# First normalization finished in groups of up to four chunks, eta loaded second, and a new order of work on four engines

### What does this kernel compute?

```python
v = einsum('bsd,ed->bse', xn, Wkv[d:]) + bkv[d:]      # xn = layernorm(x)
scale = 2.0 / (b * d)
def step(W, inp):                                     # 256 steps, one after the other
    xt, vt = inp
    y = xt @ W.T
    gW = scale * ((y - vt).T @ xt)
    return W - eta * gW, y
x = x + layernorm(ys)
# second block, on xn3 = layernorm(x); weights are integers / 127, HIDDEN = 384
h = silu(xn3 @ wg.T) * (xn3 @ wu.T)
x = x + layernorm(h @ wd.T)
```

### What was edited?

The first norm is now finished per entry of a list `NORMS`, not per unit: units 0 to 3 alone, then two units (four chunks) at a time, the last three units (six chunks) together. From the seventh chunk (chunk 6) on, the epsilon, the two copies of the mean, the power and the shift are thus one instruction each for four or six chunks; the statistics per chunk stay. The column of eta is loaded on SyncE's queue right behind chunk 0, the bias on ScalarE's queue, with a semaphore of its own. VectorE makes the centering matrix behind the statistics of chunks 0 and 1 instead of ahead of them. Two of the 11 leading warm-up products are gone (each is two of the matmuls counted above). The lists of calls of all four engines are reordered; the ends of the lists, from chunk 30 of the chain on, are nearly the same.

```diff
+    NORMS = [(0,), (1,), (2,), (3,), (4, 5), (6, 7), (8, 9), (10, 11), (12, 13), (14, 15, 16)]
...
-        neg_half = sb("neg_half", [P, GC])
+        neg_half = sb("neg_half", [P, 3 * GC])
...
-        def cols_of(u):
-            return slice(UNITS[u].start, UNITS[u].stop)
+        def cols_of(k):
+            return slice(UNITS[NORMS[k][0]].start, UNITS[NORMS[k][-1]].stop)
+
+        def norm_of(u):
+            return next(k for k, units in enumerate(NORMS) if u in units)
...
             load_x(0)
-            sp.dma_start(b_col[:], bkv[0, D:2 * D].rearrange("(p o) -> p o", o=1)).then_inc(attn_params_loaded, 16)
+            sp.dma_start(eta_col[:], eta.partition_broadcast(P)).then_inc(eta_loaded, 16)
...
-            def rstd_of_x(u):
-                cols = cols_of(u)
-                pool.wait_ge(var1_done, u + 1)
-                g.tensor_tensor(rstd1[:, cols], var1[:, cols], neg_half[:, 0:len(UNITS[u])],
+            def rstd_of_x(k):
+                cols = cols_of(k)
+                pool.wait_ge(var1_done, k + 1)
+                g.tensor_tensor(rstd1[:, cols], var1[:, cols], neg_half[:, 0:cols.stop - cols.start],
                                 ALU.pow).then_inc(rstd1_done, 1)
...
             def write_xn(u):
-                act.wait_ge(shift1_done, u + 1 - ON_VECTOR)
+                act.wait_ge(shift1_done, norm_of(u) + 1 - ON_VECTOR)
...
             def sum_weights():
-                act.wait_ge(attn_params_loaded, 3 * 16)
+                act.wait_ge(attn_params_loaded, 2 * 16)
...
-            act.dma_start(eta_col[:], eta.partition_broadcast(P)).then_inc(eta_loaded, 16)
+            act.dma_start(b_col[:], bkv[0, D:2 * D].rearrange("(p o) -> p o", o=1)).then_inc(bias_loaded, 16)
...
-            def x_mean_var(u):
-                dve.wait_ge(raw_done, UNITS[u].stop)
-                for n in UNITS[u]:
+            def x_mean_var(k):
+                dve.wait_ge(raw_done, cols_of(k).stop)
+                for n in range(cols_of(k).start, cols_of(k).stop):
...
-            fill_consts()
-            make_center()
             x_stats(0)
             x_mean_var(0)
             x_stats(1)
             add_eps(0)
+            negated_means(0)
             x_mean_var(1)
-            negated_means(0)
+            make_center()
+            scale_eta()
             add_eps(1)
             negated_means(1)
-            scale_eta()
             write_first_xn(0)
...
-            keep_warm(11)
+            keep_warm(9)
             x_transposed(0)
...
+            x_transposed(3)
             ffn_weights(0)
             t_third(0)
             t_third(1)
-            x_transposed(3)
             n_squared(2)
             k_transposed(0)
+            gram(3)
             k_transposed(1)
-            gram(3)
+            chain_e(0, 0)
             x_transposed(4)
-            chain_e(0, 0)
             t_first(2)
...
```

More of the change, by code:

```diff
@@ L369, in _ @@
             rstd_of_x(4)
-            shift_xn(1)
+            shift_xn(2)
             i_plus_nt(2)
+            shift_xn(3)
+            shift_xn(4)
+            i_plus_nt(3)
             rstd_of_x(5)
-            shift_xn(2)
-            shift_xn(3)
-            i_plus_nt(3)
             i_plus_nt(4)
-            rstd_of_x(6)
[L378 to L384, removed]
+            inverse_root(0, 2)
+            shift_xn(5)
+            shift_xn(6)
+            inverse_root(0, 3)
+            i_plus_nt(5)
+            rstd_of_x(6)
             inverse_root(1, 2)
-            shift_xn(6)
-            shift_xn(7)
             i_plus_nt(6)
@@ L390, in _ @@
             inverse_root(2, 2)
[L391 to L392 removed]
+            rstd_of_x(7)
+            shift_xn(7)
             inverse_root(2, 3)
@@ L587, in _ @@
             write_xn(3)
-            copy_wvt()
+            copy_ut()
             evict_q(0)
             evict_q(1)
+            evict_xt(3)
             write_xn(4)
-            evict_xt(3)
+            evict_kt(0)
             evict_nsq(2)
-            evict_kt(0)
             ffn_weights(0)
-            evict_kt(1)
[L597 to L601, removed]
+            evict_e(0, 0)
+            evict_xt(4)
+            write_xn(5)
+            ffn_weights(1)
+            evict_q(2)
+            evict_kt(1)
+            take_y(0, 0)
             evict_nsq(3)
-            take_y(0, 0)
             evict_e(0, 1)
@@ L652, in _ @@
-            silu_tile(1, 2)
             square_ffn(0)
             evict_kt(6)
+            evict_x3hi(2)
+            evict_xt(8)
+            silu_tile(1, 2)
             evict_e(4, 1)
+            take_y(4, 0)
             square_x2(3)
-            take_y(4, 0)
             silu_tile(2, 0)
-            evict_nsq(8)
+            take_y(4, 1)
             silu_tile(2, 1)
+            write_xn(11)
             evict_e(5, 0)
             evict_q(7)
-            take_y(4, 1)
+            evict_nsq(8)
@@ L664, in _ @@
+            square_ffn(1)
+            evict_x3hi(3)
             evict_xt(9)
-            write_xn(11)
-            evict_x3hi(3)
+            evict_e(5, 1)
             silu_tile(2, 2)
-            evict_e(5, 1)
+            take_y(5, 0)
             evict_kt(7)
-            take_y(5, 0)
-            square_ffn(1)
             square_x2(4)
             silu_tile(3, 0)
+            take_y(5, 1)
+            write_xn(12)
+            silu_tile(3, 1)
+            write_xn(13)
+            evict_q(8)
@@ L709, in _ @@
             evict_q(10)
+            take_y(7, 1)
             evict_xt(12)
             silu_tile(5, 2)
+            evict_x3hi(6)
+            take_y(8, 0)
+            square_ffn(4)
+            evict_e(8, 1)
             write_xn(15)
-            evict_x3hi(6)
+            evict_kt(10)
             square_x2(7)
-            evict_e(8, 1)
-            evict_kt(10)
-            take_y(8, 0)
             silu_tile(6, 0)
-            square_ffn(4)
-            silu_tile(6, 1)
             evict_nsq(12)
             evict_e(9, 0)
+            silu_tile(6, 1)
+            evict_q(11)
+            evict_xt(13)
             take_y(8, 1)
-            evict_q(11)
             silu_tile(6, 2)
             evict_x3hi(7)
-            evict_xt(13)
+            evict_kt(11)
+            evict_e(9, 1)
             take_y(9, 0)
             square_ffn(5)
-            evict_e(9, 1)
+            evict_nsq(13)
+            square_x2(8)
             silu_tile(7, 0)
-            evict_kt(11)
-            square_x2(8)
-            evict_nsq(13)
+            silu_tile(7, 1)
+            evict_xt(14)
+            evict_q(12)
             evict_e(10, 0)
-            silu_tile(7, 1)
+            write_xn(16)
             take_y(9, 1)
-            evict_q(12)
+            silu_tile(7, 2)
             take_y(10, 0)
-            evict_xt(14)
-            silu_tile(7, 2)
             evict_x3hi(8)
+            square_ffn(6)
+            evict_nsq(14)
             evict_e(10, 1)
+            evict_kt(12)
             square_x2(9)
-            evict_kt(12)
-            take_y(10, 1)
[L747 to L752, removed]
+            silu_tile(8, 0)
+            evict_xt(15)
+            silu_tile(8, 1)
+            evict_q(13)
+            evict_e(11, 0)
+            take_y(10, 1)
             silu_tile(8, 2)
-            evict_q(13)
-            evict_xt(15)
+            evict_x3hi(9)
             take_y(11, 0)
-            evict_x3hi(9)
             evict_e(11, 1)
@@ L760, in _ @@
             evict_kt(13)
+            silu_tile(9, 0)
             square_x2(10)
-            silu_tile(9, 0)
+            evict_nsq(15)
+            take_y(11, 1)
+            silu_tile(9, 1)
+            evict_q(14)
             evict_e(12, 0)
-            silu_tile(9, 1)
-            take_y(11, 1)
-            evict_q(14)
+            evict_xt(16)
             square_ffn(8)
+            silu_tile(9, 2)
+            evict_x3hi(10)
             evict_e(12, 1)
+            evict_kt(14)
+            square_x2(11)
             take_y(12, 0)
[L770 to L774, removed]
+            square_ffn(9)
+            silu_tile(10, 0)
+            silu_tile(10, 1)
             take_y(12, 1)
             evict_e(13, 0)
[L777 to L780, removed]
+            evict_nsq(16)
+            silu_tile(10, 2)
             evict_q(15)
-            silu_tile(10, 2)
-            take_y(13, 0)
             evict_x3hi(11)
+            square_x2(12)
             evict_e(13, 1)
-            square_x2(12)
             square_ffn(10)
@@ L1147, in _ @@
             write_x3lo(5)
-            negated_means(15)
+            h_tile(4, 2)
             write_n(11)
+            update_u(7, 1)
             write_m(11)
-            update_u(7, 1)
+            write_result(3)
+            first_product(10)
+            h_tile(5, 0)
+            h_tile(5, 1)
             write_xn3(6)
-            h_tile(5, 0)
-            first_product(10)
-            h_tile(5, 1)
-            write_x2(7)
             update_u(8, 0)
-            second_product(10)
-            write_result(3)
```

(204 more changed lines are left out.)

393 lines of the change are left out of this document (179 added, 214 removed).

### What does the profiler show before the change?

The page is one execution under the profiler, slowest core; times in us unless marked ns, Lnnn a source line. Parts: engine busy times, 40 slices in busy tenths (PEclk is TensorE's granted clock), DMA queues, the critical chain, the costliest instruction groups (busy, mean ns, idle before and its releaser), DMA issues.

```text
span 124.3 us, 3655 instructions
## 1 busy us (share of the span) xinstructions
PE 118.3 (95%) x1066; PEld 116.2 (93%) x1066; DVE 96.5 (78%) x396; ACT 100.1 (81%) x434; POOL 72.4 (58%) x128
## 2 busy tenths in 40 slices
PE   6999999999999999999999999999999999999960
PEld 6988999999999999999999999999999999888950
DVE  1798899989999788686898579685877787776940
ACT  0699889999998989999887788887688878897740
POOL 6768958887598449755646169614364434274260
PEclk9999999999999999999999999999999999999998
DMA  1574333200000101001010101000100101101112
GB/s 28 157 221 140 100 101 102 71 5 3 0 3 0 26 21 45 0 11 37 0 28 22 42 0 47 3 21 21 47 21 21 42 5 45 27 15 35 29 48 63
DMA packets 10066, 5.14 MB, mean 41 GB/s; under 512 B 928, under 2 KB 10016, under 8 KB 10048
## 3 DMA queue, kind: packets, MB, share of 16 engines
q1 hardware_dynamic: 9112, 4.46, 13.0%
q10 hardware_dynamic: 840, 0.33, 1.0%
q0 software_dynamic: 96, 0.13, 0.3%
HBM read 2.82 MB, written 2.10 MB: 40 GB/s over the span
## 4 chain that ended last, share of the span: by engine, by line
PE 88%; DMA 3%; ACT 2%; ACTq 2%; DVE 1%; issue 1%; POOLq 0%; POOL 0%
PE ps_down L1363 16%; PE ps_ffn L1346 9%; PE ps_ffn L1348 8%; PE ps_y L1308 6%; PE ps_chain L1316 6%; PE ps_y L1320 6%; PE ps_tgn L1380 5%; PE ps_pq L1418 5%; PE ps_tgn L1387 5%; PE ps_pq L1396 4%; PE ps_ffn L1431 3%; PE ps_pq L1410 3%; PE ps_pq L1403 3%; DMA w_rows<-L_attn_Wkv_dram 3%; PE ps_tgn L1374 3%; ACTq L571 1%
## 5 line engine op out<-in xcount | busy, mean ns | idle before, releaser
L339 POOL TENSOR_TENSOR rstd<-meansq,neg_half 128x2 f32<-128x2 f32 (+1 forms) x52 | 35.2, 680 | 41.9 <-ACT squares L472 41.4
L1363 PE MATMUL ps_down<-downT,h 128*128 128x128 f32 x174 | 24.0, 276 | 0.0
L1363 PEld LDWEIGHTS ps_down<-downT,h 128*128 128x128 f32 x174 | 21.6, 192 | 0.4 <-DVE X L976 0.3
L885 DVE SCALAR_TENSOR_TENSOR h<-ps_ffn,silu 128x256 f32<-128x256 f32 x45 | 18.6, 416 | 3.7 <-ACT silu L477 3.5
L477 ACT ACTIVATE silu<-ps_ffn 128x256 f32<-128x256 f32 x45 | 17.1, 385 | 3.6 <-PE ps_ffn L1348 2.6
L1346 PE MATMUL ps_ffn<-x3hi,gateT 128*128 128x256 f32 x45 | 15.8, 352 | 0.2 <-DVE h L885 0.2
L880 DVE SCALAR_TENSOR_TENSOR UT<-ps_chain,neg_c,UT 128x128 f32<-128x128 f32 x31 | 10.7, 346 | 5.5 <-PE ps_chain L1316 4.9
L355 POOL TENSOR_SCALAR xs<-xn 128x256 f32<-128x256 f32 (+1 forms) x17 | 14.0, 829 | 0.3 <-DVE xn L918 0.3
L498 ACT ACTIVATE xn<-X,shift,rstd 128x128 f32<-128x128 f32 x30 | 13.1, 492 | 0.0
L345 POOL TENSOR_TENSOR rstd<-var,neg_half 128x2 f32<-128x2 f32 (+1 forms) x17 | 12.1, 710 | 1.8 <-DVE var L905 1.6
L1308 PE MATMUL ps_y<-UT,TT 128*128 128x128 f32 x64 | 12.8, 282 | 0.0
(11 more groups left out here) (157 smaller groups left out, 347.3 us busy)
## 6 DMA issues: line engine op xcount, KB each, us to landing
out_dram<-X SPq DMA_DIRECT2D x30, 64.0 KB
X<-L_attn_x_dram SPq DMA_DIRECT2D x29, 64.0 KB
gate_i<-L_ffn_w_gate_dram SPq DMA_DIRECT2D x1, 192.0 KB, 3.3
up_i<-L_ffn_w_up_dram SPq DMA_DIRECT2D x1, 192.0 KB, 3.4
down_i<-L_ffn_w_down_dram SPq DMA_DIRECT2D x1, 192.0 KB, 3.5
X<-L_attn_x_dram POOLq DMA_DIRECT2D x2, 64.0 KB, 3.1
out_dram<-X ACTq DMA_DIRECT2D x2, 64.0 KB
X<-L_attn_x_dram ACTq DMA_DIRECT2D x1, 64.0 KB
```

The costliest lines, as they stand in the source:

```text
L339: g.tensor_tensor(rstd[i][:, cols], meansq[i][:, cols], neg_half[:, js], ALU.pow).then_inc(rstd_done[i], 1)
L885: v.scalar_tensor_tensor(out=h[ffn_buffer(c)][t][:], in0=tile_bank(c, t)[:, GC:2 * GC, :], scalar=QSCALE * QSCALE * SQRT_D, in1=silu[ffn_b ...
L1363: last = mm(down_rows(c, j), h[ffn_buffer(c)][t][:, j, :], downT[:, t, :], start=(t == 0), stop=(t == HT - 1))
```

### How fast was the old version?

| | before |
|---|---|
| time, median of 3 (lowest, highest) | 125.94 us (125.89, 126.25) |
| profiled execution: time, span | 126.02 us, 124.3 us |
| TensorE (PE) busy | 118.3 us (95%), 1066 matmuls |
| VectorE (DVE) busy | 96.5 us (78%), 396 instructions |
| ScalarE (ACT) busy | 100.1 us (81%), 434 instructions |
| GpSimd (POOL) busy | 72.4 us (58%), 128 instructions |
| chain that ended last | PE 88%, DMA 3%, ACT 2%, ACT's queue 2%, DVE 1% |
| statistics of the first norm: mean and variance (L900), epsilon (L905), two copies of the mean (L910, L912) | DVE 3.8, 3.2, 2.7 and 2.7 us |
| power of the first norm (L345), shift (L350) | POOL 12.1 us in 17, 3.0 us in 15 |

### What was predicted before the run?

TensorE was taken to bound the kernel, with no gap between 30 and 40 us. From 125.94 us, 0.1 us in the head and 0.3 us late were subtracted, giving 125.5 us, range 124.8 to 126.3 us.

### Faster or slower?

New time over old: 1.0054, so slower.

| | before | after |
|---|---|---|
| time, median of 22 executions (lowest, highest) | 125.88 us (125.64, 126.35) | 126.64 us (125.79, 127.49) |
| profiled execution: time, span | 126.02 us, 124.3 us | 126.11 us, 124.1 us |
| span, median (lowest, highest) | 124.25 us (123.9, 125.1), 84 executions measured beside the experiments | 124.1 us (123.9, 124.3), 22 executions |
| time less span of the same execution, median (lowest, highest) | 1.75 us (1.67, 2.27), the same 84 | 2.59 us (1.68, 3.49), the same 22 |

The ratio of after to before is 1.0054, with a 95% interval of 1.0037 to 1.0071: slower, while the span is a little shorter. The span covers the instructions; spans are on record to 0.1 us, so a single time less span is good to 0.05 us.

A forecast was written before the change was run, and what follows sets the result against it.

The forecast's parts named there:

- 125.94 - 0.1 - 0.3 = 125.5 us: Whole kernel: time before, less 0.1 us gained in the head and 0.3 us late in the chain, gives 125.5 us.
- The head: Start of kernel: earlier eta starts the first transpose about 0.4 us earlier; unmoved weight rows leave 0.1 us of gain.
- The late stretch: TensorE, 108 to 112 us: about 0.55 us slack; earlier last Gram matrices and products recover about half, 0.3 us.
- The way to the other side that was named: Norm of units 4 and 5 waits for both; unit 4's transpose slips, kernel takes 126.5 us; chance of slower 0.2.

### Why was the prediction wrong?

The kernel took 126.64 us where 125.5 us was predicted and 125.88 us had been measured beside it.

**The main cause lies outside of the span**, the stretch from the first to the last instruction. The changed kernel's instructions end a little earlier than before (median span 124.1 us against 124.25 us), but the execution then lasts a median of 2.59 us more than the span, against 1.75 us: -0.15 + 0.84 = +0.69 us. The medians of the times differ by 0.76 us, or by 0.60 us against the 84 executions of the kernel before that have spans. That the loss is there is measured. What it is, is shown in part: it goes with the last 16 KB transfer of the instruction queue that follows TensorE. Of eleven profiled executions (before, after and nine variants), the five with 1.7 to 1.8 us outside of the span have this transfer ahead of the last instruction, at 116 to 120 us; the six with 1.9 us or more do not: in four it is not recorded, in two it starts at 125.2 and 125.8 us, behind the end, and there the time ends as the transfer lands. With 48 unread TensorE instructions put into the head of the changed kernel, the block was loaded at 115.7 us and all six executions had 1.78 to 1.82 us outside.

**The step that failed** is the sum "125.94 - 0.1 - 0.3 = 125.5 us", a gain in the head and one late in the chain, taken off the time before. It adds differences of the span to the time and so takes the 1.7 us between them as fixed; they became 2.59 us. In the kernel before they nearly were fixed (77 of 84 executions at 1.85 us or less), and the profile's page gives no row for them; only the profiled time beside the profiled span shows that they exist. The gain of 0.4 us inside of the span was put too high as well: the span fell by 0.15 us.

**The head, predicted 0.1 us gain** (eta and the first transpose 0.4 us earlier, most of it lost again to weight rows that land as before). The mechanism was right: eta came 0.48 us earlier, the first transpose started 0.41 us earlier, and the weight rows, landing at 6.6 us as before, took it back. The first mask product of VectorE started at 7.88 us instead of 7.94 us, a gain of 0.06 us.

**The late stretch, predicted 0.3 us gain** (half of the 0.55 us that the count of products between 108 and 112 us seemed to leave free). This term was wrong. TensorE was busy 3.76 of these 4 us before and after, with the same wait of 0.24 us for the gated activation at 111 us. Fewer products per microsecond than between 30 and 40 us were taken for idle time, but the same row showed only 0.24 us without a product, and this order left that in place. All in all TensorE's last products started 0.14 us earlier.

**The way to the other side that was named** (the norm of four chunks comes late and everything slips to 126.5 us) is not what happened, though the time is near; that is luck. The power of four columns took 1.01 us, close to the estimate of 1.05 us, and unit 4's transpose slipped by 0.14 us; TensorE had other work, unit 3's transpose 0.85 us earlier, and its last products came earlier, not later.

**Rivals that fell.** The two missing warm-up products: put back, the changed kernel still took 126.32 us with up to 3.28 us outside of the span; taken out of the kernel before, they left 1.75 us outside as the median. The instruction counts of GpSimd and VectorE: restored one at a time or both with the warm-up, up to 3.46 us remained. The loads and the extra semaphore: undone, up to 3.31 us remained.

**What stays open.** The two late transfers that were caught went with 1.91 and 1.92 us, 0.2 us more than the usual 1.7 us, and no profile was kept of an execution with more than 2.04 us; so how the remainder reaches 2.4 to 3.5 us, as in 13 of the changed kernel's 22 executions, is not shown, though it did not occur with the 48 added instructions. Nor is it known why the changed kernel misses the last block so often: with the warm-up put back it has the same number of TensorE instructions as before, 2291, and the same last products, and still ten of twelve executions had more than 1.85 us outside. Whether the order or the grouped norm does it was not separated. The added instructions were not tried behind TensorE's last product, where they would leave the span alone.

### What carries over to other kernels?

Compare time and span per execution before explaining a difference by the trace: when the span falls and the time rises, look behind the last instruction, at the transfers of the instruction queues. A change that removes or reorders instructions can move the load of a queue's last block past the end: seen twice here, at 0.2 us each. In this kernel the time outside of the span grew by 0.84 us, more than all that the change gained inside, and only part of that is traced to the block. Taking warm-up products out can cost span: nine of them with late eta gave spans up to 125.5 us in the kernel before and in the changed one. It did not with early eta, where 22 executions had no span over 124.3 us although TensorE idles for 0.59 us there too.

### What did the runs show of the hardware?

The changed kernel's 22 spans lie within 0.4 us, its times within 1.7 us. TensorE's change from half pace (1.2 GHz) to full pace (2.4 GHz) comes at another moment in each execution: the warm-up products follow each other after 0.213 us at half pace and 0.112 us at full pace, and the change came near 4.4 us in the changed kernel, between 6.1 and 7.2 us in the kernel before and after 9.8 us in that kernel with nine products and a gap of 0.53 us. The Trainium skill, "TensorE: Matmul & The Clock Gate", section "What's actually happening", says that the number of slow products differs between runs of one kernel; the traces agree: the changed kernel and its two variants with memsets on GpSimd or VectorE have the same head, and 15, 17 and 14 slow steps in their warm-up. The profile's clock column shows 1.00 in all of these stretches, because it counts a stretch without a clock record as 1.00: the traces' clock records at full level begin at 4.4 us (changed), 7.0 us (before) and 10.3 us (before with nine products). Ahead of the first record the pace of the products has to be read instead.
